# Second feed-forward layer: seven outer products over blocks of 512 rows, four of them split again into seven inner products

**Profiler page.** The page is one execution under the profiler, slowest core; times in us unless marked ns, Lnnn a source line. Parts: engine busy times, 40 slices in busy tenths (PEclk is TensorE's granted clock), DMA queues, the critical chain, the costliest instruction groups (busy, mean ns, idle before and its releaser), DMA issues.

```text
span 2515.2 us, 43290 instructions; the slowest of 8 cores (2509.1 to 2515.2 us)
## 1 busy us (share of the span) xinstructions
PE 2490.5 (99%) x15211; PEld 1470.8 (58%) x15211; DVE 1547.0 (62%) x2492; ACT 920.2 (37%) x2133; POOL 424.5 (17%) x327
## 2 busy tenths in 40 slices
PE   7999999999999999999999999999999999999999
PEld 3544444444445888888888886444444444444444
DVE  4756876788677555555555556765665565555553
ACT  4666565444444555556555553000000000000000
POOL 0011110001111553211121110111111111111110
PEclk9999999999999999999999999999999999999999
DMA  9579988565335322322322234355555555554553
GB/s 295 180 213 212 274 209 176 154 169 164 104 110 158 120 102 104 126 109 102 118 101 102 104 108 106 117 163 170 162 168 172 166 161 158 163 155 155 155 155 103
DMA packets 146755, 379.77 MB, mean 151 GB/s; under 512 B 53696, under 2 KB 70096, under 8 KB 132976
## 3 DMA queue, kind: packets, MB, share of 16 engines
q1 hardware_dynamic: 106832, 238.48, 30.1%
q0 software_dynamic: 21280, 73.50, 10.7%
q10 hardware_dynamic: 18432, 65.02, 8.8%
HBM read 251.09 MB, written 117.47 MB: 147 GB/s over the span
## 4 chain that ended last, share of the span: by engine, by line
PE 97%; DMA 1%; DVE 1%; issue 0%; ACTq 0%; ACT 0%; DVEq 0%; POOLq 0%
PE ps L1469 30%; PE ps L1385 29%; PE ps L1278 17%; PE ps L1265 9%; PE ps L1477 7%; PE ps L1375 2%; PE ps L1284 1%; DMA r<-w1t 1%; DMA w2s<-wkt 1%; PE ps L1441 0%; PE ps L1242 0%; ACTq L1108 0%; PE ps L1291 0%; DVE r L919 0%; ACT xnt L1103 0%
## 5 line engine op out<-in xcount | busy, mean ns | idle before, releaser
L1385 PE MATMUL ps<-xnt,w1s 128*128 128x256 bf16 (+1 forms) x3840 | 478.2, 273 | 0.1
L1278 PE MATMUL ps<-xnt,r 128*128 128x512 bf16 (+3 forms) x2304 | 460.9, 361 | 0.0
L879 DVE COPY ps<-ps 128x512 f32<-128x512 f32 x360 | 251.8, 700 | 338.7 <-PE ps L1385 334.8
L1195 ACT ACTIVATE r<-ps,b1l 128x256 f16<-128x256 f32 x944 | 369.8, 480 | 208.5 <-DVE ps L883 208.5
L1385 PEld LDWEIGHTS ps<-xnt,w1s 128*128 128x128 fp8e4 x3840 | 375.7, 98 | 44.0 <-issue 0.3
L1213 ACT ACTIVATE ps<-ps 128x512 f32<-128x512 f32 x96 | 55.9, 582 | 905.4 <-PE ps L1477 841.8
L1385 PE MATMUL ps<-xnt,w2s 128*128 128x256 f16 (+1 forms) x2880 | 373.2, 273 | 0.5 <-DVE ps L879 0.5
L1278 PEld LDWEIGHTS ps<-xnt,r 128*128 128x128 bf16 x2304 | 219.6, 98 | 234.1
L1385 PEld LDWEIGHTS ps<-xnt,w2s 128*128 128x128 fp8e4 x2880 | 281.7, 98 | 33.6 <-issue 1.0
L735 DVE TENSOR_REDUCE r<-ps 128x1 f32<-128x512 f32 (+3 forms) x288 | 184.4, 644 | 121.8 <-PE ps L1278 112.2
L1080 ACT ACTIVATE ps<-ps,r 128x512 f32<-128x512 f32 (+3 forms) x288 | 180.0, 625 | 208.0 <-DVE r L735 206.9
(11 more groups left out here) (150 smaller groups left out, 2644.1 us busy)
## 6 DMA issues: line engine op xcount, KB each, us to landing
hs<-r SPq DMA_DIRECT2D x60, 1024.0 KB, 5.5
r<-x SPq DMA_DIRECT2D x93, 512.0 KB, 6.4
xnt<-xs SPq DMA_DIRECT2D x30, 1024.0 KB, 6.5
w1s<-hs ACTq DMA_DIRECT2D x60, 512.0 KB, 9.8
r<-hs ACTq DMA_DIRECT2D x60, 512.0 KB, 8.5
w2s<-x SPq DMA_DIRECT2D x35, 512.0 KB, 4.6
w2s<-w1t POOLq DMA_DIRECT2D x32, 512.0 KB, 7.8
xs<-xnt SPq DMA_DIRECT2D x16, 1024.0 KB, 5.7
```

Of the source, the lines that this page charges most:

```text
L879: v.tensor_copy(bank(fbank(R, dst)), bank(fbank(R, src))).then_inc(v_k, 1)
L1195: a.activation(h6(hc(i, u // 2))[:, :, g, t % 4, h], w, AF.Gelu, bias=b1l[:, t + 16 * g:t + 16 * g + 1]).then_inc(a_g, 1)
L1278: m = t.matmul(b, qt[:, o:o + 128], xnt[:, c * 4096 + j * 512:c * 4096 + j * 512 + w], start=j == 0, stop=j == NJ - 1)
L1385: k = t.matmul(bank(fbank(R, which))[:, q * 256:(q + 1) * 256], w[:, j, f * 128:(f + 1) * 128], x[:, j, :], start=fresh and q == 0 and j = ...
```

**Timings so far.**

| what | before |
|---|---|
| measured time, median of 3 | 2518.59 us |
| time of the profiled execution | 2516.8 us |
| span of the profile (slowest core, core 3) | 2515.2 us |
| TensorE busy in the span | 2490.5 us (99%) |
| VectorE, ScalarE, GpSimd busy | 1547.0, 920.2, 424.5 us |
| 1800 to 2500 us (second layer): TensorE busy | 700.00 us |
| the same stretch: VectorE, ScalarE, GpSimd busy | 404.56, 40.57, 108.94 us |
| the same stretch: DMA share, rate | 0.50, 156 GB/s |
| 950 to 1690 us (first layer, and the first steps of the second): TensorE, VectorE, GpSimd busy | 738.54, 422.70, 134.22 us |
| 2500 us to the end: TensorE busy | 11.93 us |
| granted TensorE clock, every core | 0.998 or 0.999 |

**Reference program.**

```python
def reference(x, Wq, bq, Wk, bk, Wv, bv, W1, b1, W2, b2):   # x: (16, 4096, 1024) float32
    xn = layernorm(x)
    Q, K, V = xn @ Wq + bq, xn @ Wk + bk, xn @ Wv + bv
    A = softmax(tril(Q @ K^T) / 32, axis=2)
    out = einsum('bqk,bql->bql', A, V)          # V times the sum of a row of A
    h = gelu(xn @ ternary(W1)^T + b1)           # 1024 -> 4096, W1 in {-1, 0, 1}
    return x + out + h @ ternary(W2)^T + b2     # 4096 -> 1024, W2 in {-1, 0, 1}
```

**Change tried.** The second layer works on blocks of 512 rows, 16 of them, and the two by two scheme is applied to 256 rows, 512 outputs and 2,048 hidden values at a time. Of the seven outer products, P1 and P2 (together called X) and P5 are computed plainly, each in two strips of 128 rows with 16 + 4 matmuls of 128x512. P6, P7, P3 and P4 are computed by the same scheme once more: seven inner products of 8 matmuls of 128x256, and the value term plainly with 16 matmuls of 128x256. The inner products of one outer product are interleaved with those of the next. Sums of quarters of the weights are made on GpSimd during the first layer and stored in memory, the value weights' too; the scaled rows are made on VectorE during the first layer and stored as well. In the code A11, A12, A21 and A22 are the quarters of a block's hidden values as they come from memory, and S1 to S4 the sums of them that the outer products need, made on VectorE together with the sums for the inner products. GpSimd adds the bias and three partial results per block, ScalarE copies banks.

```diff
+ROUNDS = ("X", "P6", "P7", "P5", "P3", "P4")
+TWO = ("P6", "P7", "P3", "P4")
+OPERAND = {"X": "A11", "P6": "X", "P7": "A21", "P5": "A11", "P3": "A12", "P4": "A22"}
...
+    NQ = 6 * NG
+    steps = []
+    for R in range(NQ + 1):
+        if R < NQ:
+            steps.append((R, "1" if role(R) in TWO else "a"))
+        if R > 0:
+            steps += [(R - 1, k) for k in (("3", "4", "v") if role(R - 1) in TWO else ("C",) if role(R - 1) == "X" else ("c",))]
+        if R < NQ:
+            steps += [(R, k) for k in (("6", "2", "5", "7") if role(R) in TWO else ("c", "A") if role(R) == "X" else ())]
...
+        def start_xv(e):
+            if e == 0:
+                sp.wait_ge(d_rs, 16 * 4)
+                sp.wait_ge(d_xs, 16 * NG)
+            else:
+                sp.wait_ge(v_xt, 4 * e)
+                sp.dma_start(xv_h.ap()[(e - 1) * 128:e * 128, :], xout).then_inc(d_xvs, 16)
+            if e < NG:
+                n = order2[e]
+                sp.dma_start(xraw, xs_h.ap()[n * 128:(n + 1) * 128, :]).then_inc(d_xt, 16)
+                sp.dma_start(xrr.rearrange("p (q c) -> p q c", q=4),
+                             rrd_h.ap()[4 * n:4 * n + 4, :].unsqueeze(0).to_broadcast([128, 4, 128])).then_inc(d_xt, 16)
...
+        def inner_sums(n):
+            gp.wait_ge(p_w2, 32)
+            if n > 0:
+                gp.wait_ge(d_wb, 16 * (2 * n + 1))
+            b11, b12, b21, b22 = eighths(source[inner[n]])
+            i1, i2, i4 = (w2in[:, m * 2048:(m + 1) * 2048].rearrange("p (f c) -> p f c", f=8) for m in range(3))
+            for m, (out, x, y) in enumerate(((i1, b12, b11), (i2, b22, i1), (b12, b22, b12), (i4, b21, i2))):
+                if m > 0:
+                    gp.wait_ge(p_in, 8 * n + 2 * m)
+                for f in (0, 4):
+                    gp.tensor_tensor(out[:, f:f + 4, :], x[:, f:f + 4, :], y[:, f:f + 4, :], ALU.subtract, saturate=False
+                                     ).then_inc(p_in, 1)
+            if n == 0:
+                store_op("P5")
+            gp.wait_ge(p_in, 8 * n + 8)
+            store_op(inner[n])
+            m = stored[inner[n]]
+            gp.dma_start(wb_h.ap()[m * 128:(m + 1) * 128, 8192:14336], w2in).then_inc(d_wb, 16)
...
+        def add_run(b, R, i, j):
+            gp.wait_ge(v_o, taken(R, "B"))
+            gp.wait_ge(v_b, 4 * b + QUARTERS.index((i, j)) + 1)
+            t = xoq(i, j)
+            gp.tensor_tensor(t, t, run, ALU.add).then_inc(p_u, 1)
...
+        def scaled(e, n):
+            k, i = divmod(n, 2)
+            v.wait_ge(d_xt, 32 * (e + 1))
+            if e > 0:
+                v.wait_ge(d_xvs, 16 * e)
+            x = xraw.rearrange("p (j i c) -> p j i c", j=NJ, i=2)[:, 4 * k:4 * k + 4, i, :]
+            r = xrr[:, i * 256:(i + 1) * 256].unsqueeze(1).to_broadcast([128, 4, 256])
+            o = (2 * i + k) * 1024
+            v.tensor_tensor(xout[:, o:o + 1024].rearrange("p (j c) -> p j c", j=4), x, r, ALU.mult).then_inc(v_xt, 1)
...
+            e, n = divmod(R - 10, 6)
+            if 0 <= e < NG and n < 4:
+                scaled(e, n)
...
+        def outer(b, name, out, x, y, op):
+            k = v.tensor_tensor(hq[out], hq[x], hq[y], op)
+            own.mark(k)
+            v.tensor_tensor(xq[out], xq[x], xq[y], op).then_inc(v_s, 1)
+        def inner_sum(b, k, i):
+            s = slot(b, OPERAND[k])
+            t11, t12, t21, t22 = (hq[s].rearrange("p (k t r c) -> p k t r c", k=2, t=8, r=2)[:, kk, :, r, :]
+                                  for r in range(2) for kk in range(2))
+            m = 0 if k in ("P6", "P3") else 1
+            s1, s2, s4 = (scr[m][:, n * 1024:(n + 1) * 1024].rearrange("p (t c) -> p t c", t=8) for n in range(3))
+            s3 = s3x.rearrange("p (t c) -> p t c", t=8) if k == "P6" else t21
+            out, x, y, op = {"1": (s1, t21, t22, ALU.add), "2": (s2, s1, t11, ALU.subtract),
+                             "3": (s3, t11, t21, ALU.subtract), "4": (s4, t12, s2, ALU.subtract)}[i]
+            if i in "24":
+                done(b, k + "." + {"2": "1", "4": "2"}[i])
+            v.tensor_tensor(out, x, y, op).then_inc(v_s, 1)
...
+        sum3(0)
+        for b in range(NG):
+            if b > 0:
+                take(b - 1, "P4", "D")
+                take(b - 1, "P4", "CB")
+            sum2(b)
+            inner_all(b, "P6")
+            sum1(b)
+            if b == 0:
...
+                bias(b, 0, 0)
+            inner_all(b, "P7")
+            take_whole(b, "X", "A")
+            take_whole(b, "X", "C")
+            sum4(b)
+            bias(b, 0, 1)
+            take(b, "P6", "A")
+            take(b, "P6", "E")
+            take(b, "P6", "D")
+            take(b, "P6", "CB")
+            inner_all(b, "P3")
+            bias(b, 1, 1)
+            take(b, "P7", "A")
+            take(b, "P7", "E")
+            take(b, "P7", "D")
+            take(b, "P7", "CB")
+            inner_all(b, "P4")
+            bias(b, 1, 0)
+            take_whole(b, "P5", "A")
+            take_whole(b, "P5", "C")
+            take(b, "P3", "A")
+            take(b, "P3", "E")
+            take(b, "P3", "D")
+            take(b, "P3", "CB")
+            if b + 1 < NG:
+                sum3(b + 1)
+                bias(b + 1, 0, 0)
+            take(b, "P4", "A")
+            take(b, "P4", "E")
+        take(NG - 1, "P4", "D")
+        take(NG - 1, "P4", "CB")
...
+        def keep_first(b, r):
+            R = rnd(b, "X")
+            a.wait_ge(pe_o, stepped[R, "ac"[r]])
+            if r == 0 and b > 0:
+                a.wait_ge(p_u, 3 * b)
+                a.wait_ge(v_o, taken(rnd(b - 1, "P7"), "B"))
+            a.activation(run[:, r, :], bank(obank(R, "AC"[r])), AF.Copy).then_inc(a_r, 1)
+        def load_h(b, which, name, step):
+            if b == NG:
+                return
+            s = slot(b, which)
+            a.wait_ge(pe_o, stepped[rnd(b - 1, name), step])
+            if which == "A21":
+                a.wait_ge(v_s, summed[b - 1, "S4"])
+            q = quarter(which)
+            a.dma_start(hq[s].rearrange("p (v x) -> p v x", v=4),
+                        hs_h.ap()[(b - 1) * 512:b * 512, q * 1024:(q + 1) * 1024].rearrange("(v p) x -> p v x", p=128)
+                        ).then_inc(d_hq[s], 16)
+            a.dma_start(xq[s], xv_h.ap()[b * 128:(b + 1) * 128, q * 1024:(q + 1) * 1024]).then_inc(d_hq[s], 16)
...
+        for b in range(NG):
+            keep_first(b, 0)
+            keep_first(b, 1)
+            for step in "167":
+                fork(b, "P6", step)
+            fork(b, "P7", "1")
+            load_h(b + 1, "A21", "P6", "v")
+            fork(b, "P7", "6")
+            fork(b, "P7", "7")
+            load_h(b + 1, "A22", "P7", "v")
+            fork(b, "P3", "1")
+            load_h(b + 1, "A11", "P5", "c")
+            fork(b, "P3", "6")
+            fork(b, "P3", "7")
+            fork(b, "P4", "1")
+            load_h(b + 1, "A12", "P3", "v")
+            fork(b, "P4", "6")
+            fork(b, "P4", "7")
...
+        def strip(R, r, name, s, ts, start):
+            out = bank(obank(R, "AC"[r]))
+            for n in ts:
+                k = t.matmul(out, hq[s][:, (2 * n + r) * 128:(2 * n + r + 1) * 128], opq[name][:, n * 512:(n + 1) * 512],
+                             start=start and n == 0, stop=False, skip_group_check=True)
+            return k
+        def strip_v(R, r, name, s):
+            out = bank(obank(R, "AC"[r]))
+            for j in range(4):
+                k = t.matmul(out, xq[s][:, (2 * j + r) * 128:(2 * j + r + 1) * 128], opv[name][:, j * 512:(j + 1) * 512],
+                             start=False, stop=j == 3, skip_group_check=True)
+            return k
...
+            third = made(s3x) if name == "P6" else own(1, 0)
+            which, lhs, rhs = {"1": ("A", own(0, 0), part(0, 0)), "2": ("A", own(0, 1), part(1, 0)),
+                               "3": ("C", made(s4), part(1, 1)), "4": ("D", own(1, 1), mixed(i4)),
+                               "5": ("E", made(s1), mixed(i1)), "6": ("B", made(s2), mixed(i2)),
+                               "7": ("B", third, part(0, 1)), "v": ("B", None, None)}[step]
...
+            if lhs:
+                for n in range(8):
+                    k = t.matmul(out, lhs(n), rhs(n), start=step in "15" and n == 0, stop=False, skip_group_check=True)
+            if step in "234v":
+                r, j = {"2": (0, 0), "3": (0, 1), "4": (1, 0), "v": (1, 1)}[step]
+                for n in range(4):
+                    k = t.matmul(out, xq[s][:, (2 * n + r) * 128:(2 * n + r + 1) * 128],
+                                 opv[name][:, n * 512 + j * 256:n * 512 + (j + 1) * 256], start=False, stop=n == 3,
+                                 skip_group_check=True)
             k.then_inc(pe_o, 1)
...
+        for R, step in steps:
+            if role(R) in TWO:
+                eighth(R, step)
```

(217 more changed lines are left out.)

516 lines of the change are left out of this document (201 added, 315 removed).

**Predicted.** TensorE was taken to bound the kernel where the change acts. From 2518.6 us, 51 us less matmul time and 3 us more for loads and the last store gave 2471 us, range 2463 to 2492 us.

**After the run.** New time over old: 1.0395, so slower.

The kernel with the change takes 2659.54 us (median of 4 runs, 2605.17 to 3018.49) against 2517.91 us before. The ratio is 1.0395, with a 95% interval of 1.0289 to 1.0501: it is slower, by about 100 us, where 47 us less were forecast. In some executions the cores of one half of the chip run slower, whatever the kernel: the ratios leave these out and the medians don't, so by its ratio the changed kernel takes about 2616 us, and the profiled execution, one of 2659.26 us, shows losses at their upper end. The profile is used to find the places, and the ratios of the experiments to price them.

What follows compares the result with a forecast made beforehand.

Steps and rivals of the forecast that it cites:

- The matmul work: Second layer: a block of 120 wide and 288 narrow matmuls takes 57.3 us; 16 blocks 917 us against 968 us.
- the forecast's 51 less and 3 more: Second layer: 51 us less matmul time; about 3 us more for loads at its start and a larger last store.
- off the path should stay the scaled rows: First layer: 64 more VectorE operations of about 1.33 us fit into gaps where VectorE idles 1.92 us.
- the result of P6 is taken after S4, only some 2 us before TensorE needs that bank, so I allow a few tenths of a microsecond per block: Second layer: VectorE, in order, takes P6's result just before TensorE needs its bank; a few tenths of a microsecond per block.
- The term for VectorE: Second layer: VectorE busy 41 of 57 us per block, 72% against 58% before; four outer sums about 3 us each.
- The strongest way named to the other side: Second layer: VectorE's order or A11's late load holds TensorE over 3.2 us per block: about 2530 us; over 2% slower 0.05.

**Why the prediction was wrong.**

The forecast was 2471 us, 47 us less than before. The changed kernel is slower by a ratio of 1.0395, which is about 100 us (its median is 2659.54 us).

**The main cause: two waits of VectorE, an engine that works through its list in order and on which TensorE's work hangs.** In the first layer VectorE waits for a load that is issued too late; in the second it waits for a product of TensorE that it doesn't need yet. Together they idle TensorE for 141 us of the profiled execution (82.6 and 58.9 us), and after many of the idle stretches the granted clock is down for a while. With both waits removed, by an edit of one line each, the kernel took 2487.23 us, a ratio of 0.9884. Each alone is worth about half: the ratio is 1.015 with the second layer's wait removed, 1.0144 with the first layer's, against 1.0395 with neither removed.

**The matmul work was right.** 120 wide matmuls at 0.2158 us and 288 narrow ones at 0.1091 us were to make a block of 57.3 us. Where nothing else held TensorE up (both waits removed, GpSimd's adds cut short) a block takes 57.34 us, the second layer 928.3 us against 974.4 before (the forecast's 51 less and 3 more make 926), and the kernel 2470.79 us. That this last number meets the forecast of 2471 is partly luck: it belongs to a kernel that leaves most of the bias and of three partial results out, and the first layer's 742.5 us are 7.5 more than before, where the forecast had nothing, while the stretch ahead of it was 5.3 us shorter. The Trainium skill states in "TensorE: Matmul & The Clock Gate", section "Wait — 56ns, not 53.3ns?", that matmuls back to back at the higher clock start N / 2.4 GHz plus about 2.5 ns apart. By it they would be 215.8 and 109.2 ns apart for 512 and 256 columns; the traces agree with 215.8 and 109.1.

**The step "off the path should stay the scaled rows" failed.** It compared durations: an operation of 1.33 us in an idle gap of 1.92 us. That comparison held in the main. The operation takes 1.22 us at its fastest and 1.61 on average, 17 of the 64 take more than 1.92 us, and yet with the load issued one store earlier the first layer takes 738.0 us with all 64 operations in it, only 3 us more than before. What the step left out is the load in front of the operation. SyncE issues it after a store that waits for ScalarE, about 10 us before VectorE arrives, and it lands 12.9 to 25.1 us after issue. The last of the 16 loads is issued 6 us after VectorE has arrived, behind loads of the second layer's operands, and alone costs VectorE 23.57 us. VectorE waits 101.5 us in 16 such places, the copies between banks stand behind it, and the first layer grows from 735.0 to 848.1 us. The landing time could not have been taken from the kernel before without thought: there a load of 1 MB landed in 6.3 us (median), and here, with the row scales, the store of the scaled rows and GpSimd's transfers beside it, in 12.0.

**The step "the result of P6 is taken after S4, only some 2 us before TensorE needs that bank, so I allow a few tenths of a microsecond per block" failed.** (The allowance isn't in the sum either, which has only the 51 us less and the 3 us more.) The tight place was looked for in P6's result and in VectorE's amount of work. It was in the next lines of the list: the inner sums of P3 wait for P7's product 3, and the taking of P7's result, which P3's own product 1 waits for, stands behind those sums and a bias. In the block looked at VectorE idles 7.14 us there and TensorE 3.89 us (3.54 in most blocks), and in ten of the 16 blocks the 16 wide matmuls that follow take 3.92 to 5.56 us in place of 3.45. In all the second layer takes 5.2 us per block more than with the waits and the long adds gone (1010.9 against 928.3 us). With the wait put on P6, whose buffer it is, it falls from 1010.9 to 945.7 us, and most of the rest is the next limit, below.

**The term for VectorE was mis-sized.** 41 us per block, 72%, was forecast; with both waits gone it is busy 84% of the time. The four outer sums take 2.29 + 0.68 us each, where about 3 was estimated, but 4 of 64 take 4.4 us in place of the 2.29. (The pace that the estimate names, 0.425 us for 512 elements, gives 4.25 us for an outer sum, so its 3 us was a guess that came true.) The sums of 1024 elements are not always 0.69 us, but 2.6 to 2.8 where a GpSimd add is running. With the adds cut short VectorE is busy 69%, and the time falls from 2487.23 to 2470.79 us. The forecast left out what GpSimd's adds do to VectorE's sums. The Trainium skill states in "SBUF — State Buffer", section "Who interferes with whom", that a VectorE instruction with two inputs in SBUF contends with a GpSimd instruction that reads SBUF, and that the port pair they share is an exclusive lock. The rows agree: a sum begun at 1634.06 us ended at 1636.64, 0.55 us after the add that ran from 1633.49 to 1636.09.

**The strongest way named to the other side was half right.** It had VectorE's order hold TensorE by over 3.2 us in every block, and the wait came to 3.54 us in most; but its condition, outer sums of 4.5 us or a late quarter A11, didn't occur, and it looked at the second layer only, where about half of the loss was.

What is open: which transfer makes the load of 1 MB land in 12 us rather than 6. With the small load of the row scales made only once, VectorE still waited 41.2 us for loads and the first layer took 769.7 us (one execution), so the small load is not all of it. The core's DMA engines were busy 82% or more of the 12.9 us behind each issue, so the sum of all transfers is the likely cause; that isn't shown by a run.

**What to carry to other kernels.**

When work is slipped into an idle gap of an engine that others wait for, check what that work itself waits for, and set the time between the load's issue (not its place in the program: what stands ahead of it in its queue's list) and its use against the landing time under the new traffic, not the old. When a list is reordered or rounds are regrouped, go through every wait that is computed from "the one before of the same kind" and ask which buffer it protects; one that is too strict leaves the results right and costs only time. And price VectorE's two-input sums together with what GpSimd does at that time.

**What was unexpected of the hardware.**

- A float16 sum of 128x1024 elements on VectorE takes 0.69 us alone and 2.58 to 2.86 us when it begins under a GpSimd add of 128x1024 float32 elements (2.5 to 2.7 us on average): in the rows looked at it ends some half a microsecond after the add. One of 4096 elements goes from 2.29 to 4.44 us.
- TensorE's idle stretches of 3.54 us, once a block, lowered the granted clock in some blocks and not in others: on the core of the profile the 16 wide matmuls behind them took 3.92 to 5.56 us in ten of the 16 blocks and 3.45 in six. Behind one of 3.89 us the clock was 0.63 and 0.85 of full speed in windows of 3 and 4 us. Over the kernel the clock is of weight. From the profiled execution of the changed kernel to that with both edits the span falls by 172 us, and TensorE's named waits from 798 us on fall by about 127 us (145 less some 18). The remaining 45 us or so fit the clock, a mean of 0.94 in the first layer that became 1.00, and 0.98 in the second that became 1.00. On another core of the changed kernel (core 6, a span of 2616.4 us) the same remainder is 28 us.
- A load of 1 MB that landed in 6.3 us in the first layer of the kernel before took 12.0 us there after the change. The core's mean rate of 173 GB/s (900 to 1540 us) doesn't show why; the DMA engines' share right behind the issues does more, 0.82 to 1 there. The longest landing, 25.1 us for the small load behind it, came with a share of 0.98.
